# The gelu result kept in its PSUM bank, and all of its high and low parts made by VectorE

**Profile.** How to read it: one execution, slowest core, us unless ns; L and a number is a source line. 1 busy time by engine, 2 the same in 40 slices (tenths; PEclk the granted TensorE clock), 3 DMA queues, 4 the chain that set the end, 5 groups by cost and what they waited for, 6 DMA issues and landing times.

```text
span 125.7 us, 2154 instructions; the slowest of 8 cores (122.2 to 125.7 us)
## 1 busy us (share of the span) xinstructions
PE 109.5 (87%) x686; PEld 94.6 (75%) x686; DVE 102.4 (81%) x334; ACT 74.1 (59%) x191; POOL 63.1 (50%) x96
## 2 busy tenths in 40 slices
PE   6619999999614999996999999989989999999991
PEld 6517999987404987895677788876777888988891
DVE  1469788999999899979899988987789977787452
ACT  5002568956490238896368678541559787788720
POOL 7335643709532696597267967921335163525300
PEclk9975569999995589999999999999999999999999
DMA  2699999996000000000000000000000000000013
GB/s 13 133 354 274 160 415 372 276 325 242 0 3 0 0 0 5 0 3 0 3 0 0 5 0 0 0 0 0 0 0 8 0 0 0 8 0 0 0 58 109
DMA packets 3823, 8.69 MB, mean 69 GB/s; under 512 B 570, under 2 KB 1092, under 8 KB 3524
## 3 DMA queue, kind: packets, MB, share of 16 engines
q1 hardware_dynamic: 3812, 8.56, 22.7%
HBM read 8.03 MB, written 0.52 MB: 68 GB/s over the span
## 4 chain that ended last, share of the span: by engine, by line
PE 48%; DVE 26%; POOL 7%; DMA 6%; ACT 5%; issue 5%; SPq 1%; POOLq 0%; ACTq 0%
PE A L347 8%; DMA WFOLD<-w_fold 6%; PE A L350 5%; PE B L546 5%; PE XA L595 4%; PE T L524 4%; PE B L394 3%; PE B L550 3%; POOL rstd L942 3%; POOL rstd L936 2%; DVE GH L1064 2%; PE A L342 2%; PE B L610 2%; DVE GL L1067 2%; PE T L386 2%
## 5 line engine op out<-in xcount | busy, mean ns | idle before, releaser
L347 PE MATMUL A<-W,HH 128*128 128x256 f32 x120 | 20.8, 296 | 2.4 <-DVE HH L1064 2.1
L347 PEld LDWEIGHTS A<-W,HH 128*128 128x128 f32 x120 | 17.2, 198 | 3.6 <-DVE HH L1064 2.3
L942 POOL TENSOR_TENSOR rstd<-ss,mhalf 128x1 f32<-128x1 f32 x24 | 13.5, 585 | 10.6 <-ACT SQ L802 10.6
L936 POOL TENSOR_TENSOR rstd<-ve,mhalf 128x1 f32<-128x1 f32 x16 | 8.8, 576 | 18.0 <-ACT NRM L722 12.3
L350 PE MATMUL A<-W,HL 128*128 128x256 f32 x60 | 14.6, 315 | 0.1
L802 ACT ACTIVATE SQ<-A,root_eps 128x256 f32<-128x256 f32 x24 | 11.4, 476 | 3.9 <-PE A L350 3.7
L810 ACT ACTIVATE NRM<-A,rstd 128x256 f32<-128x256 f32 x24 | 11.3, 475 | 3.9 <-POOL rstd L942 3.5
L821 ACT ACTIVATE G<-T,vec,gam 128x256 f32<-128x256 f32 x24 | 12.2, 559 | 1.4 <-PE T L524 0.8
L931 POOL TENSOR_TENSOR HL<-H,HH 128x256 fp32r<-128x256 f32 x10 | 7.9, 789 | 10.2 <-ACT HH L815 7.0
L342 PE MATMUL A<-rows_s,sel 128*128 128x256 f32 x28 | 9.9, 365 | 3.5 <-ACT X L777 3.5
L350 PEld LDWEIGHTS A<-W,HL 128*128 128x128 f32 x60 | 10.3, 198 | 1.6 <-DVE HL L1067 0.4
(11 more groups left out here) (240 smaller groups left out, 291.4 us busy)
## 6 DMA issues: line engine op xcount, KB each, us to landing
QI<-q SPq DMA_DIRECT2D x6, 256.0 KB, 14.9
WF<-scales SPq DMA_DIRECT2D x6, 256.0 KB, 13.7
BN<-lru_b SPq DMA_DIRECT2D x1, 1024.0 KB, 13.1
CT<-lru_c SPq DMA_DIRECT2D x1, 1024.0 KB, 16.4
X<-x SPq DMA_DIRECT2D x2, 256.0 KB, 6.9
WFOLD<-w_fold SPq DMA_DIRECT2D x1, 512.0 KB, 7.2
WGATE<-w_gates SPq DMA_DIRECT2D x1, 512.0 KB, 8.2
WP<-w_p SPq DMA_DIRECT2D x2, 256.0 KB, 9.9
```

Source lines behind the costliest of these rows:

```text
L347: pe.matmul(out, hi[:, k, i * P:(i + 1) * P], W[:, slot, wp, k, :], start=(first and wp == 0), stop=False)
L936: pool.tensor_tensor(rstd[:, t:t + 1], ve[:, t:t + 1], mhalf[:], ALU.pow).then_inc(ln_rstd, 1)
L942: pool.tensor_tensor(rstd[:, t:t + 1], ss[:, t:t + 1], mhalf[:], ALU.pow).then_inc(ff_rstd, 1)
```

**Old kernel.**

| | before |
|---|---|
| time, median of 3 runs | 126.77 us (126.18 to 127.24) |
| span of the profiled execution, slowest core | 125.7 us (cores 122.2 to 125.7); its own time was not recorded |
| TensorE matmul busy | 109.5 us, 87% of the span |
| VectorE busy | 102.4 us, 81% |
| ScalarE busy | 74.1 us, 59% |
| GpSimd busy | 63.1 us, 50% |
| chain that ended last | TensorE 48%, VectorE 26%, GpSimd 7%, DMA 6%, ScalarE 5% |

**Task.**

```python
def _L0_ffn_ref(x, qweights, scales, biases, lora_a, lora_b, ln_gamma, ln_beta):
    ...
    h = x
    for blk in range(3):
        i0, i1 = (2 * blk, 2 * blk + 1)
        y = _qlora_linear(h, qweights[i0], scales[i0], biases[i0], lora_a[i0], lora_b[i0])
        y = _layernorm(y, ln_gamma[blk], ln_beta[blk])
        y = jax.nn.gelu(y, approximate=False)
        y = _qlora_linear(y, qweights[i1], scales[i1], biases[i1], lora_a[i1], lora_b[i1])
        h = y + h
    return h
...
x = x + _L0_ffn_ref(_layernorm(x, axis=-1), ...)
x = x + _L0_attn_b_ref(_layernorm(x, axis=-1), ...)
x = x + _L0_ffn_ref(_layernorm(x, axis=-1), ...)
```

**Modification.** ScalarE writes the gelu back over its input, in the bank of `T`, instead of into `G` in SBUF. VectorE's casts and subtractions read the bank, and all low parts are VectorE's, also the three of half 1 that GpSimd made. Since the bank now holds the gelu until its low part is made, TensorE's next transposes into it wait for the low part (`g_lo0`, `g_lo1`) instead of the gelu (`g_done`).

```diff
-        def g_low_on_dve(use, b, j):
-
-            return use == 1 or b == NBLK - 1 or b == j == 0
...
                     elif r == LN3:
-                        pe.wait_ge(g_done, KC * NPAIR * NBLK)
+                        pe.wait_ge((g_lo0, g_lo1)[t], NPAIR * NBLK)
...
                             else:
-                                pe.wait_ge(g_done, KC * (NPAIR * f + j - 1) + c + 1)
+                                pe.wait_ge((g_lo0, g_lo1)[c], NPAIR * f + j)
...
                     act.wait_ge(t_mm, KC * (NPAIR * f + j) + c + 1)
-                    act.activation(G[j][:, c], T[:, c, 0:PT], ACT.Gelu, scale=gam[:, b, c:c + 1],
+                    act.activation(T[:, c, 0:PT], T[:, c, 0:PT], ACT.Gelu, scale=gam[:, b, c:c + 1],
                                    bias=col(V_BET + b, c)).then_inc(g_done, 1)
...
-            def g_low(use, b, j):
-                n = NPAIR * ffn(use, b) + j
-                pool.wait_ge(g_hi, KC * (n + 1))
-                low(GL[j][:, 1], G[j][:, 1], GH[j][:, 1], g_lo1)
...
-                        if not g_low_on_dve(use, b, j):
-                            g_low(use, b, j)
...
                     dve.wait_ge(g_done, KC * n + c + 1)
-                    high(GH[j][:, c], G[j][:, c], g_hi)
+                    high(GH[j][:, c], T[:, c, 0:PT], g_hi)
...
                 dve.wait_ge(g_hi, KC * n + 1)
-                low(GL[j][:, 0], G[j][:, 0], GH[j][:, 0], g_lo0)
-                if g_low_on_dve(use, b, j):
-                    dve.wait_ge(g_hi, KC * (n + 1))
-                    low(GL[j][:, 1], G[j][:, 1], GH[j][:, 1], g_lo1)
+                low(GL[j][:, 0], T[:, 0, 0:PT], GH[j][:, 0], g_lo0)
+                dve.wait_ge(g_hi, KC * (n + 1))
+                low(GL[j][:, 1], T[:, 1, 0:PT], GH[j][:, 1], g_lo1)
```

**Outcome.** The edit cost 1.5% of the run time.

The changed kernel takes 128.61 us (median of 20 runs, 127.44 to 130.52) against 126.92 us for the kernel before (20 runs, 126.18 to 128.05). The ratio is 1.0147, with a 95% interval of 1.0123 to 1.0170: slower by about 1.9 us. A ratio compares only fast runs (in a slow one half of the cores shows a lower clock, or the time is over 1.5% above the fastest of its kernel), so it can differ from the quotient of two medians.

The account below looks back on a forecast made before the run. VectorE was taken as nearly full in the first use, TensorE in the second. First use +1.4 us, second use +0.2 us and GpSimd's relief -0.2 us gave +1.4 us: 128.2 us, between 126.5 and 129.7 us.

Parts of the forecast that it names:

- the term for the first use: First feed-forward use: 12 slower casts and three moved subtractions add 2.8 us to VectorE; half reaches the end, +1.4 us.
- Cost of an operation: VectorE: a high cast takes 424 ns from PSUM against 328 ns from G; the subtraction costs the same, 413 or 415 ns.
- GpSimd's relief gives something back ... -0.2 us: First use: GpSimd's reciprocal root stood behind its own subtraction some 0.4 us; half of that may count, -0.2 us.
- The second use: Second feed-forward use: 0.26 us more VectorE work a step, of which a step loses 0 to 0.1 us; +0.2 us over six.
- The later release of the bank: Second use: low parts end at 104.88 us, the next transposes into the bank start only at 106.03, so it costs nothing.
- The strongest rival: First use: GpSimd's 0.4 us relief counts fully in three steps, VectorE's work hides; 125.6 us (faster by over 1%: 0.12).

**Why the prediction was right, and where it was not.**

The kernel was forecast at 128.2 us, between 126.5 and 129.7 us, slower by over 1% with a chance of 0.55. It took 128.61 us, a ratio of 1.0147 (1.0123 to 1.0170). The direction and the size hold, but by luck in part: the term for the first use, +1.4 us, met a measured 1.36 us that is the sum of a gain of 1.8 us and a loss of 3.1 us, neither of which the prediction had.

The main cause of the slowdown: with its three low parts of the gelu moved to VectorE, GpSimd reaches its weight subtractions (1.3 us each) earlier, and on most cores three of them (on two cores only the first) fall on VectorE operations with all operands in SBUF that stand ahead of TensorE's next input. These stretched from 0.16 to 1.25 us, from 0.16 to 1.15 us and, where the operation alone takes 0.41 us, to 1.38 us. With GpSimd merely held back in those three places, and all of the change's work kept, the time from first to last gelu fell from 66.06 to 63.85 us, where the kernel before takes 63.95 us, and the ratio to it from 1.0147 to 0.9941 (0.9881 to 1.0000).

The SBUF page of the Trainium skill, "SBUF — State Buffer" (§ Who interferes with whom), has a rule for this: VectorE and GpSimd share one pair of SBUF ports; a cast or tensor_scalar in a two-port mode, or an operation with two SBUF inputs beside a GpSimd one that reads SBUF, blocks until the other has ended, and the order of issue decides which of them does. The traces agree for GpSimd's subtractions: a tensor_scalar on two elements a partition took 1.25 us instead of 0.16, two casts 1.57 instead of 0.48, a subtraction with two SBUF inputs 1.38 instead of 0.41. A second sign agrees as well: with a PSUM source there was no stall (0.84 us for two casts beside a GpSimd subtraction). They do not show it for GpSimd's reciprocal roots on 128x1 elements, which also have their operands in SBUF: the same tensor_scalar took 0.16 us beside them.

Point by point:

- Cost of an operation. A cast from PSUM was put at 424 ns and the subtraction at 0.41 us from either side. They measured 413 and 409 ns. Right.
- The first use. The prediction put 2.8 us of added VectorE work there, let half of it reach the end, +1.4 us, without a row for the half, and gave 0.2 us back for GpSimd's relief. The first use grew by 1.36 us, but not so, and the agreement is luck. With the gelu's place changed alone and the low parts left with GpSimd, the first use got 1.8 us shorter (27.69 to 25.90 us) and the kernel faster, 0.9909 (0.9862 to 0.9956): of it 1.5 us is one step, in which the two high casts were stalled by GpSimd when they read SBUF and are not when they read PSUM (0.74 us), and in which VectorE, earlier by that, passed an operation of the recurrent unit before GpSimd's next weight subtraction could stall it (0.79 us). The move then added 3.1 us (25.90 to 29.05). Of these, 2.3 us went when GpSimd was held back in three places (26.73 us). What the other 0.8 us is stays open. It isn't shown to be the price of the three subtractions: with the gelu left in SBUF and only they moved, one core met no new collision, and its first use took 27.58 us against 27.69 us. They may cost together with the slower casts, or holding GpSimd back may cost.
- The step that failed is "GpSimd's relief gives something back ... -0.2 us". It had the wrong sign: the relief cost 2.3 us. The trace of the kernel before had the material for it: VectorE's pair of high casts took 1.57 us beside a weight subtraction at 77.67 us and 0.48 us elsewhere, and its small operations on four elements took 0.15 us or, beside GpSimd, 0.7. Whoever moves GpSimd's work in time moves these stalls.
- The second use. Forecast were 0 to 0.1 us a step, +0.2 us. It grew by 0.54 us (20.32 to 20.86), and it did so with the PSUM source alone (20.88) and not with the move alone (20.32), so the gelu's place is shown to be the cause (only the three subtractions of the first use were moved), and within it the timeline points to the slower casts. Three of its steps cost 0.09 to 0.12 us each: the low part of half 1 now ends after TensorE wants it. A fourth cost 0.28 us. In it the h update ended so late that GpSimd was first (103.26 against 103.30 us) and VectorE's high cast of h was stalled, 0.84 us instead of 0.29; in the kernel before the low part of h behind it was stalled instead, 0.84 us where it now takes 0.43, so only a part of that stall is new. The fifth got 0.05 us shorter. The mechanism was right for three of the steps, the stall in the fourth was not foreseen, and the size was 2.7 times too small.

```profile
103.26 0.73 POOL L927 TENSOR_TENSOR HL<-H,HH 128x256 fp32r<-128x256 f32 x1 [0.89 <-ACT HH L811]
...
103.30 0.84 DVE L1053 CAST HH<-H 128x256 fp32r<-128x256 f32 x1
...
105.18 0.74 DVE L1056 TENSOR_TENSOR GL<-T,GH 128x256 fp32r<-128x256 f32 x2
105.35 0.64 PE L542 MATMUL B<-GH,W 128*128 128x256 f32 x4
...
105.83 0.53 PE L546 MATMUL B<-GL,W 128*128 128x256 f32 x2
```

This is the step of 0.28 us in the timeline of the changed kernel. VectorE's high cast of h starts 0.04 us after GpSimd's low part and takes 0.84 us, where it took 0.29 us. Further down the low parts end at 105.92 us, 0.09 us after TensorE came to the first of them at 105.83, and the pair of products with the low part takes 0.53 us where the kernel before had 0.40.

- Between the uses 0.21 us came that the prediction didn't have. They lie between the last gelu of the first use and TensorE's next product for the recurrent unit, 3.52 us (83.33 to 86.85) against 3.31 us (82.97 to 86.28); from there to the first gelu of the second use both kernels take 12.63 us. The slower casts are not on TensorE's path there: the changed kernel shows no wait of TensorE for them in this stretch, while the kernel before shows two (0.30 and 0.18 us). What differs is that the last gelu starts earlier against TensorE's queue, which has the product of the pair before still to do (at 83.42 us; in the kernel before at 81.59 us). So these 0.21 us seem to give back a part of what the last gelu of the first use gained. This was only read, not tried; the PSUM source alone has it too (16.15 us) and the move alone doesn't (15.94).
- The later release of the bank was forecast to cost nothing, and no wait of TensorE for it is in the trace. Right.
- The strongest rival was a gain by GpSimd's relief, 125.6 us. The relief came, and its effect was the opposite.

**What to carry to other kernels.**

Before work is taken off GpSimd, look at what it will start earlier and at which VectorE operations stand at that time ahead of the critical path; a tiny operation in SBUF can cost the whole length of GpSimd's one. Groups whose mean is well above the shortest of their form, with no change of shape, tell where such stalls lie already. A PSUM source makes an fp32 cast slower (0.41 against 0.29 us here) but takes it out of the collisions, and which of the two counts is read step by step; a wait of GpSimd on VectorE's progress is a cheap way to move a collision, and a cheap test of whether it matters. Here the best of the kernels measured was the one that keeps the gelu in PSUM and leaves the three low parts with GpSimd (0.9909 of the kernel before).

**What the runs showed of the hardware that was not expected.**

- A tensor_scalar on 128x2 elements took 1.25 us beside a GpSimd subtraction of 128x512 that had started 0.06 us earlier, and 0.16 us otherwise. The time added (1.09 us on 128x2, 0.99 on 128x4, 0.97 on 128x256 elements) followed what GpSimd's operation had left to run (1.23, 1.13 and 1.10 us), not the size of the operation that was stalled.
- GpSimd's reciprocal roots on 128x1 elements (some 0.55 us each) stalled nothing: the same tensor_scalar took 0.16 us beside them in the kernel before.
- ScalarE's gelu from PSUM back to PSUM took a mean of 530 ns, against 559 ns into SBUF.
- A difference of 0.04 us in who came first (103.26 against 103.30 us) decided which of two operations was stalled, by 0.55 us or by 0.41, and the same program took 64.83, 66.06 or 66.89 us from first to last gelu on different cores.
